# Attention stage of a decoder layer: normalising a head group one slot later, and low quarters, sums and output products in other slots

**Profiler page.** How to read it: one execution, slowest core, us unless ns; L and a number is a source line. 1 busy time by engine, 2 the same in 40 slices (tenths; PEclk the granted TensorE clock), 3 DMA queues, 4 the chain that set the end, 5 groups by cost and what they waited for, 6 DMA issues and landing times.

```text
span 300.5 us, 4754 instructions; the slowest of 8 cores (298.6 to 300.5 us)
## 1 busy us (share of the span) xinstructions
PE 280.6 (93%) x1823; PEld 232.3 (77%) x1825; DVE 244.5 (81%) x351; ACT 192.9 (64%) x270; POOL 54.4 (18%) x38
## 2 busy tenths in 40 slices
PE   8798999999988999898888998999999999999994
PEld 8786888888857877776765664788788898988993
DVE  2696898764678999988989868899989998987922
ACT  1424956768847747856867765477677887866510
POOL 0092082033101110844852000000000000000000
PEclk9999999999999999999997999999999999999999
DMA  6989359583964031049059999946999999990002
GB/s 161 304 289 355 113 160 301 183 261 111 224 232 140 2 85 57 1 130 254 3 149 294 333 296 316 343 148 209 309 336 311 366 341 299 355 308 7 0 2 70
DMA packets 16662, 61.29 MB, mean 204 GB/s; under 512 B 1440, under 2 KB 6240, under 8 KB 12544
## 3 DMA queue, kind: packets, MB, share of 16 engines
q1 hardware_dynamic: 16640, 60.99, 64.0%
HBM read 60.46 MB, written 0.52 MB: 203 GB/s over the span
## 4 chain that ended last, share of the span: by engine, by line
PE 63%; DVE 24%; DMA 4%; issue 3%; POOL 3%; ACT 1%; SPq 1%; ACTq 0%; DVEq 0%
PE bank L508 31%; PE bank L822 11%; PE bank L547 8%; DMA base_raw<-watt 4%; PE bank L578 3%; POOL k_rot L1136 3%; DVE pT_lo L1290 2%; DVE ext_lo L1168 2%; PE bank L627 2%; PE bank L588 2%; DVE base_lo L1176 2%; DVE k_rot L1252 1%; DVE bank L1259 1%; DVE base_lo L1168 1%; DVE neg_max L1285 1%
## 5 line engine op out<-in xcount | busy, mean ns | idle before, releaser
L1168 DVE TENSOR_TENSOR ext_lo<-ext_raw,w_hi 128x2048 fp32r<-128x2048 f32 (+2 forms) x19 | 42.5, 2242 | 5.4 <-ACT w_hi L894 5.2
L894 ACT ACTIVATE w_hi<-base_raw 128x2048 fp32r<-128x2048 f32 (+1 forms) x20 | 38.3, 1922 | 12.4 <-DMA base_raw<-watt 6.4
L1168 DVE TENSOR_TENSOR base_lo<-base_raw,w_hi 128x2048 fp32r<-128x2048 f32 (+1 forms) x18 | 41.1, 2292 | 4.9 <-ACT w_hi L894 4.5
L894 ACT ACTIVATE w_hi<-ext_raw 128x2048 fp32r<-128x2048 f32 (+2 forms) x19 | 35.7, 1879 | 6.7 <-PE bank L789 3.7
L956 ACT ACTIVATE prob<-bank,neg_max 128x512 f32<-128x512 f32 x32 | 22.1, 691 | 14.7 <-DVE neg_max L1285 14.7
L508 PE MATMUL bank<-w_hi,x3T_hi 128*128 128x512 f32 (+1 forms) x88 | 24.0, 394 | 0.3 <-ACT x3T_hi L1063 0.3
L508 PE MATMUL bank<-w_hi,xT_hi 128*128 128x512 f32 x80 | 22.0, 397 | 1.7 <-DVE w_hi L1366 1.7
L508 PE MATMUL bank<-w_hi,x3T_lo 128*128 128x512 f32 (+1 forms) x88 | 23.4, 388 | 0.0
L1290 DVE SCALAR_TENSOR_TENSOR pT_lo<-bank,pT_hi 128x512 f16<-128x512 f32 x32 | 21.7, 682 | 2.1 <-ACT pT_hi L962 2.0
L1285 DVE TENSOR_REDUCE neg_max<-bank 128x1 f32<-128x512 f32 x32 | 21.2, 682 | 2.6 <-PE bank L578 2.6
L962 ACT ACTIVATE pT_hi<-bank 128x512 f16<-128x512 f32 x32 | 19.1, 598 | 6.3 <-PE bank L588 6.0
(11 more groups left out here) (190 smaller groups left out, 624.4 us busy)
## 6 DMA issues: line engine op xcount, KB each, us to landing
base_raw<-watt SPq DMA_DIRECT2D x12, 1024.0 KB, 9.8
ext_raw<-wgu SPq DMA_DIRECT2D x12, 1024.0 KB, 10.8
base_raw<-wgu SPq DMA_DIRECT2D x8, 1024.0 KB, 11.7
ext_raw<-wdown SPq DMA_DIRECT2D x7, 1040.0 KB, 11.4
base_raw<-wdown SPq DMA_DIRECT2D x4, 1040.0 KB, 12.1
c_raw<-ctx SPq DMA_DIRECT2D x8, 512.0 KB, 7.9
base_raw<-watt SPq DMA_DIRECT2D x8, 512.0 KB, 8.3
gb_raw<-gu_b SPq DMA_DIRECT2D x5, 384.0 KB, 9.3
```

The costliest lines, as they stand in the source:

```text
L894: nc.scalar.activation(w_hi[:, c % NW, 0:width(c)], raw(c)[:, 0:width(c)], ACT.Copy).then_inc(w_hi_made, 1)
L1168: nc.vector.tensor_tensor(low(c)[:, 0:n], raw(c)[:, 0:n], w_hi[:, c % NW, 0:n].bitcast(F32), ALU.subtract).then_inc(low_made["V"], 1)
```

**Starting point.**

- time, 3 runs: 302.55 us median (301.84 to 315.32)
- profiled execution, its own time: 302.31 us
- its span, slowest core: 300.5 us (cores 298.6 to 300.5)
- granted TensorE clock, mean of a core: 0.989 to 0.998
- TensorE busy: 280.6 us (93%)
- VectorE busy: 244.5 us (81%)
- ScalarE busy: 192.9 us (64%)
- GpSimd busy: 54.4 us (18%)
- chain that ended last: PE 63%, DVE 24%, DMA 4%, issue 3%, POOL 3%

**Task.**

```
x = x + attn(layernorm(x))           # 32 heads of 32, rotary embedding, softmax over 512 keys, then Wo
x = x + matmul(fake_quant(layernorm(x)), fake_quant(ctx))      # 512 x 1024 by 1024 x 1024, batch of 2
x = x + ffn(layernorm(x))            # silu(gate) * up, then down; hidden 2752, each with a LoRA of rank 16
```

**Patch.**

`attn_norm` of groups 0 to 5 goes from slot 4g+13 to slot 4g+14, that of the last two stays in slots 37 and 41, and the reciprocal goes with it. In slot 4g+14 it stands behind the probability's low part and `attn_low`. The low part of the probabilities stands ahead of `attn_low` within a slot. The four low quarters of key chunk 9 go from slot 4, ahead of the low part of the first keys in slot 5, to slots 5 and 6, behind it. In slot 33 the sums of group 5 stand at the head of the slot. Output products 2 and 3 of half 0 go from slots 34 and 35 to 33 and 34, the residual of half 0 from slot 36 to 34, and high and low quarters of the first feed-forward chunks by one or two slots.

```diff
+NORM_SLOT = [HG * g + SUM_LAG + 1 for g in range(6)] + [37, 41]
 TURN_SLOT = [HG * g + 17 for g in range(6)] + [39, 42]
 HIGH_SLOT = {...
-             O0 + 3: (28, 29, 30, 31), O0 + 4: (32, 32, 33, 33), O0 + 5: (36, 36, 37, 37), O0 + 6: (39, 39, 40, 40)}
-LOW_SLOT = {9: (4, 4, 4, 4), 10: (8, 10, 12, 14), 11: (16, 18, 20, 22), NATT: (34, 35, 36, 37),
-            NATT + 1: (38, 39, 40, 40), NATT + 2: (42, 43)}
-OUT_SLOT = [[32, 33, 34, 35, 37, 39, 42], [35, 36, 37, 38, 39, 40, 41]]
-RESIDUAL_SLOT = [36, 38]
+             O0 + 3: (28, 29, 30, 31), O0 + 4: (34, 34, 34, 34), O0 + 5: (36, 36, 37, 37), O0 + 6: (39, 39, 40, 40)}
+LOW_SLOT = {9: (5, 5, 6, 6), 10: (8, 10, 12, 14), 11: (16, 18, 20, 22), NATT: (35, 36, 37, 38),
+            NATT + 1: (39, 40, 40, 41), NATT + 2: (42, 43)}
+OUT_SLOT = [[32, 33, 33, 34, 37, 39, 42], [35, 36, 37, 38, 39, 40, 41]]
+RESIDUAL_SLOT = [34, 38]
+EARLY_SUMS = 33
...
             def attn_norm(g):
                 heads = slice(HG * g, HG * (g + 1))
+                nc.vector.reciprocal(rinv[:, heads], sums[:, heads]).then_inc(rinv_made, 1)
                 dve.wait_ge(o_summed, g + 1)
...
             def attention_slot(i):
                 group = at_slot(i, SUM_LAG)
+                if i == EARLY_SUMS:
+                    attn_sums(group)
+                if 0 <= i - TURN_LAG - 1 < NH:
+                    prob_low(i - TURN_LAG - 1)
                 if turned_group(i - 1) is not None:
                     attn_low(turned_group(i - 1))
-                if 0 <= i - TURN_LAG - 1 < NH:
-                    prob_low(i - TURN_LAG - 1)
...
-                if group is not None:
-                    heads = slice(HG * group, HG * (group + 1))
-                    nc.vector.reciprocal(rinv[:, heads], sums[:, heads]).then_inc(rinv_made, 1)
+                if group is not None and i != EARLY_SUMS:
                     attn_sums(group)
-                    attn_norm(group)
+                if i in NORM_SLOT:
+                    attn_norm(NORM_SLOT.index(i))
                 for c, slots in LOW_SLOT.items():
```

More of the change, by code:

```diff
@@ L712, in _ @@
                         add_residual(h)
-                    if i in OUT_SLOT[h]:
-                        output_product(OUT_SLOT[h].index(i), h)
+                    for g in range(NG - 1):
+                        if i == OUT_SLOT[h][g]:
+                            output_product(g, h)
                 if turned_group(i) is not None:
```

**Effect.** Faster: a run takes 2.6% less time than it did.

The changed kernel took 294.85 us (median of six runs, lowest 294.27). Some executions of every kernel here ran several per cent slower on the cores of one die, and ratios and tables leave such executions or cores out. The ratio to the kernel before is 0.9738, with a 95% interval of 0.9718 to 0.9757, that is 7.9 us of 302.5 us.

The account below looks back on a forecast made before the run. TensorE's waits for VectorE in the attention slots were taken as the bound; 0.8 + 3.0 + 0.6 = 4.4 us, less 0.2 us for weights, took 302.3 to 298.1 us, range 295.8 to 301.2 us.

Parts of the forecast that it names:

- What bounds the stage: Attention slots: TensorE, the busiest engine, stands still for VectorE, 4.6 us for pT_lo, 1.5 us for kT_lo, 1.1 us for sums.
- First keys: Four low quarters (2.49 us) behind kT_lo: score(0) up to 1.5 us sooner, about 0.65 us lost later, about 0.8 us left.
- Normalising: Normalisation put behind aT_lo and pT_lo fills VectorE's wait for the scores: three groups at 1.0 us give 3.0 us.
- nothing comes: Normalisation in earlier groups: TensorE was full there, so moving it gains nothing.
- Last slots: Earlier sums, products and residual fill part of a wait up to 1.1 us; TensorE busy 9.91 in 10, so 0.6 us.
- The feed-forward part: Behind the attention stage: waits for TensorE, starts earlier by the stage's gain, less 0.2 us for weights coming no sooner.
- The way to the other side: Feed-forward weights no sooner, low quarters delay first chunks: 303 us, 308.6 us with lower clock; slower by over 2%: 0.03.

**Why the prediction was right in direction and too small.**

The kernel became 2.6% faster (ratio 0.9738, 7.9 us), where 4.2 us were forecast: 298.1 us, with a range from 295.8 to 301.2 us. The 294.85 us measured lie below that range, and faster by over 2%, which was given a chance of 0.16, is what happened.

Four events cut the stage below: the first key shuffle, the scores of head groups 1 and 7 (score 1, score 7), and the first statistics behind the output projection. The low parts pT_lo (of a head's turned probabilities) and aT_lo (of a group's turned output) are VectorE's, and a score waits for both.

The main cause: VectorE's normalisation of a head group stood on the way to the scores that TensorE waited for, stretched by GpSimd. In the kernel before it took 1.0 to 1.4 us in the four groups where GpSimd made low quarters, and 0.29 us in the others. With this part alone moved behind the low parts that release the scores, the kernel took 3.4 us less (ratio 0.9886), and the way from score 1 to score 7 went from 64.65 to 60.97 us.

On the cores at full clock the stage took 98.85 us before and 91.94 us after, 6.9 us less, where the forecast had 4.4 us. Each part alone took out 3.1 us (normalisation), 0.8 us (first keys) and 1.2 us (last slots), 5.1 us against the 4.4 us of the sum. The step that failed is the sum itself: it put at nothing what the parts do for each other, 1.15 us, and the order of pT_lo and aT_lo, 0.66 us; and for the last slots it took TensorE for full and so counted half of what they gave.

- **What bounds the stage.** Right: TensorE's waits for VectorE. They held 4.6 us for pT_lo, 1.5 us for kT_lo and 1.1 us for the sums; after the change 1.2 us are left in front of the scores, 1.0 us of it in front of score 1, ahead of any normalisation, and TensorE's busy time is the same but for 1.0 us.
- **First keys, 0.8 us forecast.** Right. Moving the four quarters alone shortened the way to score 1 from 15.17 to 14.30 us, and nothing of the 0.87 us was given back later. The steps came out too: score 0 came 1.5 us sooner behind the shuffle (4.46 against 5.99 us), and the quarters, 2.49 us, then held the maxima back, so that the gap to score 1 grew by 0.66 us, where 0.65 us were reckoned.
- **Normalising, 3.0 us forecast, from three groups at 1.0 us.** The mechanism was right, the size short. Moved alone it gave 3.68 us between scores 1 and 7: 0.26, 0.14, 1.19, 0.88, 0.88 and 0.33 us in the six gaps. That "nothing comes" from the earlier groups missed 0.40 us: TensorE had pauses of 0.2 and 0.3 us there. Behind score 7 0.56 us of the gain went again, as TensorE then waited for pT_lo in the next slot; that the net of 3.1 us lies so near the forecast is in part luck. Four groups, not three, were stretched. The row of 1.03 us was taken as the instruction's own work, and it was not asked why it was so long. With the sums read from PSUM, so that the normalisation has one input in SBUF, it took 0.29 us in the midst of GpSimd's quarters, in its old place, and the kernel gained 3.3 us (ratio 0.989) without moving it.
- **pT_lo ahead of aT_lo, not counted at all.** This step is missing from the forecast. With this order alone undone in the changed kernel the stage took 92.60 instead of 91.94 us. With aT_lo first, VectorE waited 0.15 us (four times) and 0.41 us (once) for ScalarE's aT_hi before it could make the pT_lo that a score needed, and TensorE waited 1.0 us in four waits in front of scores 3 to 6; with pT_lo first 0.2 us in one wait were left. Added to the normalisation alone, the order took 0.87 us out of the stage (two cores at full clock).
- **Last slots, 0.6 us forecast.** Of the three terms this one missed by most for its size. Moved alone, these slots shortened the way from score 7 to the statistics from 19.26 to 17.82 us, 1.44 us (1.23 us at full clock, so 0.2 us of it is the lower clock), and the kernel by 1.7 us (ratio 0.9944). The forecast held TensorE for full there, from a window with 9.91 us busy in 10. But that window began behind the pause: from 155 to 160 us TensorE was busy 2.87 us of 5. A window of 10 us had hidden it, and part of what looked busy was a lower granted clock (0.84).
- **A sum of single terms.** The parts also help each other, which no term counted. At full clock normalisation, key quarters and last slots took 3.09, 0.84 and 1.17 us out of the stage alone, and 6.25 us together. 0.74 us of the difference lies in the gap before score 7: 10.93 us before, 10.61 with the normalisation moved, 10.97 with the last slots moved, 9.91 with both. Two waits stood one behind the other there, that of TensorE for the sums and that of the scores for pT_lo; to take away one leaves the other. 0.44 us lies behind score 7, 19.05 us before: the normalisation alone lengthened it by 0.56 us and the last slots alone shortened it by 1.23 us, but with both it was 1.11 us shorter.
- **The feed-forward part starts sooner by what the stage gains, less 0.2 us.** Right in kind. From the statistics to the end of the span 119.99 us went by instead of 119.58 us, so 0.4 us were given back, no more than the cores of one execution differ by (119.4 to 120.7 us after the change). The way to the other side, that the weights come no sooner and give the gain back, did not happen, with the DMA engines full (0.99 to 1.00) in both kernels.

In all, the parts of the stage add up: 3.09 + 0.84 + 1.17 us alone, 1.15 us for each other and 0.66 us for the order give 6.91 us at full clock. What stays open is about 1 us of the 7.9 us of the kernel's time, which the stage (7.18 us less by the median of the cores, 0.4 us of it given back) does not hold.

**What to carry to other kernels.**

When an instruction on the critical chain is longer than its sisters of the same shape, ask what the other engines do beside it before its place is costed: here 0.29 us became 1.0 to 1.4 us, and both cures, another place or one operand in PSUM, were worth 3.3 to 3.4 us of the kernel's time each (3.1 and 2.7 us of the stage at full clock). When parts are compared by traces, compare cores of the same granted clock: the medians of all cores hid 0.6 us of what the order was worth. Look for pauses in windows shorter than the pause's neighbourhood, since 10 us at 99% busy stood next to 5 us at 57%. Where two waits end one behind the other in the same slots, cost the two changes together, and put an instruction whose input is late (aT_lo) behind the one whose input is there (pT_lo).

**What the runs showed of the hardware.**

**VectorE and GpSimd.** A VectorE instruction on 128x128 elements with both inputs in SBUF took 0.29 us alone, 0.98 to 1.43 us in the kernel before when it came beside GpSimd's 128x512 subtractions (5.03 us for four), and ended about 0.15 us after the one that GpSimd was at. With one of its inputs in PSUM it took 0.29 us beside the same subtractions. aT_lo, with one SBUF input, took 0.28 us beside them in the kernel with the sums in PSUM. Which of the two came first counted: with the last slots moved alone, the normalisation of one group began about 0.04 us ahead of a GpSimd subtraction on core 0, took 0.29 us, and GpSimd's four took 5.15 us instead of 5.03 us:

```profile
134.23 5.15 POOL L1130 TENSOR_TENSOR base_lo<-base_raw,w_hi 128x512 fp32r<-128x512 f32 x4 [0.62 <-ACT w_hi L905]
137.94 0.29 DVE L1308 SCALAR_TENSOR_TENSOR attn<-attn,rinv 128x128 f32<-128x128 f32 x1
```

The Trainium skill, "SBUF — State Buffer", section "Who interferes with whom", says that a VectorE instruction with two SBUF inputs contends with a GpSimd instruction that reads SBUF, as its second input comes through a shared read interface. These runs agree with it, by the 1.03 us beside GpSimd and the 0.29 us with one input in PSUM.

**TensorE's clock behind a pause.** In the kernel before, four of the eight cores showed a lower granted clock right behind the pause of 155 to 160 us, four did not. Core 4 and core 3, windows of 5 us (stretch, PE, PEld, DVE, ACT and POOL busy, clock, DMA share, GB/s):

```profile
155.00:160.00 5.00, 2.87 (x26) 1.83 (x22) 4.40 (x10) 4.79 (x12) 4.60 (x4) 1.00 1.00 292
160.00:165.00 5.00, 4.45 (x30) 3.40 (x30) 4.59 (x8) 2.78 (x7) 0.00 (x0) 0.66 1.00 303
```

```profile
155.00:160.00 5.00, 2.77 (x21) 1.64 (x19) 4.40 (x9) 5.00 (x12) 4.42 (x4) 1.00 1.04 272
160.00:165.00 5.00, 4.26 (x43) 3.46 (x44) 4.86 (x9) 3.02 (x8) 0.00 (x0) 1.00 1.05 320
```

The figure of 0.66 is a mean of time at full speed (2.4 GHz) and at half (1.2 GHz). Score 7 to the statistics took 20.28 us on core 4 and 19.07 us on core 3. In the changed kernel, with TensorE busy 4.64 us of 5 in the same slots (core 7, 150 to 155 us), no core had such a stretch there, and all eight took 17.70 to 17.72 us. With the last slots moved alone that stretch was free of it too (17.81 to 17.84 us), but behind the wait of 1.6 us before score 4, still there, the next gap took 11.43 to 12.08 us on five cores and 10.96 to 10.99 us on the other three. The same wait of 1.6 us stood in the kernel before, and there no core had a lower clock behind it. So a pause on TensorE can cost up to 1.2 us more than its own length, and not on every core.
